# DLRM tower on one core: the last transfers spread over three queues, the first half's parts formed earlier, and 24 unread matmuls

## The chip, the core and the metric

The kernel runs on one core of one Trainium2 chip. A core has a matrix engine (PE, with its weight loads shown as PEld), a vector engine (DVE), a scalar engine (ACT), GpSimd (POOL) and a sync engine (SP), each with its own instruction queue. They meet through semaphores. Transfers are issued by SP, ACT or POOL and run on 16 DMA engines of the core. The metric is the device time of one execution in microseconds (us).

## The reference

For 2048 samples, 26 table rows of 128 numbers are looked up and stacked with a dense row of 128. All pairs of the 27 rows are multiplied (27 x 27 dot products per sample, upper triangle), and the result goes through three layers.

```
e = jnp.stack([tbl_0[ids[:, 0]], ..., tbl_25[ids[:, 25]]], axis=1)
combined = jnp.concatenate([dense_features[:, None, :], e], axis=1)      # 2048 x 27 x 128
interactions = jnp.einsum('bfd,bgd->bfg', combined, combined)
z = jnp.concatenate([dense_features, interactions[:, iu0, iu1]], axis=1)
h = jnp.concatenate([z, r_dense_features], axis=1)                       # 2048 x 607
h = jnp.maximum(h @ W_top1 + b_top1, 0.0)                                # 512
h = jnp.maximum(h @ W_top2 + b_top2, 0.0)                                # 256
y = h @ W_top3                                                           # 1
```

## The kernel before

The batch is worked off in 8 turns of 256 samples, each turn in two halves of 128 (index b). In a turn, ten small tables are looked up on PE by one-hot products (lines 296 and 297: the table's high part and its low part, each 128x256), sixteen tables are gathered by POOL with indirect transfers (line 275) and transposed on PE (line 312). The Gram products of a half (`gram`, line 333) go to two PSUM banks, psT and psG; ACT and DVE move them to `gsb` (lines 569 and 427, two copies per bank and engine).

From `gsb` the 27 x 27 products have to reach the layout in which layer 1 takes them: `spread_triple` (line 182) is one transfer inside SBUF, and nine of them per half fill `terms`. Their heights in partitions are 2, 5, 8, 11, 14, 18, 20, 24 and 26, with rows of 384 numbers (1,536 bytes). When all nine of a half have landed, ACT forms the high part of the half's terms (`high_terms`, line 574) and DVE the low part (`low_terms`, line 475). Layer 1 (lines 350, 351 and 355) takes high and low parts of both halves at once, in four chunks of twelve products each; ACT applies bias and relu (line 578), layer 2 (line 362) and layer 3 (line 370) follow, and ACT moves and stores the row `y`.

The layers of a turn run in the next turn, in among that turn's look-ups. Only for the last turn nothing follows that could cover them: after the last Gram products, the moves, the nine transfers, the high and low parts and the three layers stand one behind the other. Of the last turn's second half, SP issues transfers 0 to 4 and ACT transfers 5 to 8, ACT behind the move and the store of the turn before's `y`. The last turn's high parts of both halves stand behind these transfers on ACT, and the low parts of both stand behind the last moves on DVE.

What orders the work is the order in which each engine's instructions are written, and the semaphores `scalar_gram` and `vector_gram` (moves done), `spread_in` (transfers landed), `high_ready`, `low_ready` and `mlp_ready`/`mlp_moved`.

Of the kernel before, what the change touches and what calls it, by code (L numbers as in the profile page):

```python
# [7 lines left out]
TURNS = 8  # L8
SPAN = 2 * P
# [7 lines left out]
BLOCKS = 8  # L17
# [22 lines left out]
TRIPLES = len(HEIGHT)  # L40
# [5 lines left out]
HIDDEN1, HIDDEN2 = 512, 256  # L46
CHUNKS1, CHUNKS2 = HIDDEN1 // P, HIDDEN2 // P
STEPS = CHUNKS1 + CHUNKS2 + 1
MID = LOOKUPS - 3


# [4 lines left out]
def build(nc, dense_t, gather_ids, lookup_ids, gather_tables, lookup_tables, w_terms, b1, w2, b2, w3, out):  # L56
# [4 lines left out]
    with ExitStack() as ctx:  # L61
# [6 lines left out]
        def sem(name):  # L68
            return ctx.enter_context(nc.semaphore(name))
# [24 lines left out]
        table_high = [sbuf(f"table_high{t}", [P, BLOCKS, D], f32r) for t in range(LOOKUPS)]  # L94
# [31 lines left out]
        scalar_gram = sem("scalar_gram")  # L126
        vector_gram = sem("vector_gram")
        spread_in = [sem(f"spread_in{b}") for b in range(2)]
        high_ready = sem("high_ready")
        low_ready = sem("low_ready")  # L130
        mlp_ready = sem("mlp_ready")
# [2 lines left out]

        SPREAD = 16 * TRIPLES

        SP_TRIPLES = 5

        block = ctx.enter_context(nc.Block())

# [35 lines left out]
        def load_table(queue, n):  # L176
            queue.dma_start(item(n)[0], lookup_tables[n]).then_inc(item_in[n], 16)  # L177

        def spread_triple(queue, b, t):

            flat = "p j s -> p (j s)"
            queue.dma_start(terms[OFFSET[t]:OFFSET[t] + HEIGHT[t], b, 0:COLS, :].rearrange(flat),
                            gsb[ROWS * b:ROWS * b + HEIGHT[t], COLS * t:COLS * (t + 1), :].rearrange(flat))\
                 .then_inc(spread_in[b], 16)

        @block.sync
        def _(sp):
            def load_ids(turn, q, first=False):

                if q >= 2 or not first:  # L190
                    sp.wait_ge(ids_spread[q % 2], turn * BANK_LOADS[q % 2] + q // 2)
                n = min(2, LOOKUPS - 2 * q)
                sp.dma_start(ids[q % 2][:, 0:n, :],
                             lookup_ids[turn:turn + 1, 2 * q:2 * q + n, :].to_broadcast([P, n, SPAN]))\
                  .then_inc(ids_in[q % 2], 16)

            def load_dense(turn):
                sp.dma_start(terms[:, :, COLS, :],
                             dense_t[:, turn * SPAN:(turn + 1) * SPAN].rearrange("d (b s) -> d b s", b=2))\
                  .then_inc(dense_in, 16)  # L200

            def spread(turn, b, triples=TRIPLES):

                sp.wait_ge(scalar_gram, turn * 4 + 2 * b + 2)
                sp.wait_ge(vector_gram, turn * 4 + 2 * b + 2)
                for t in range(triples):
                    spread_triple(sp, b, t)

            load_ids(0, 0, True)
            sp.dma_start(idx[:, :, :], gather_ids).then_inc(idx_in, 16)  # L210
            load_table(sp, 0)
            load_ids(0, 1, True)
            for n in range(2, LOOKUPS):
                load_table(sp, n)
            load_ids(0, 2)
            load_dense(0)
            sp.dma_start(w2s[:, :, :], w2.rearrange("(k p) n -> p k n", p=P)).then_inc(constants_in, 16)
            sp.dma_start(w3s[:, :], w3).then_inc(constants_in, 16)
            sp.dma_start(b1s[:, :], b1).then_inc(constants_in, 16)
            sp.dma_start(b2s[:, :], b2).then_inc(constants_in, 16)  # L220
            load_ids(0, 3)
            load_ids(0, 4)
            load_ids(1, 1)
            load_ids(1, 0)

            sp.wait_ge(item_low, LOOKUPS)
            for j in range(TERMS):
                n = LOOKUPS + j
                sp.dma_start(item(n)[0], w_terms[:, j, :]).then_inc(item_in[n], 16)
            sp.dma_start(w_again, w_terms[:, TERMS, :]).then_inc(item_in[ITEMS - 1], 16)  # L230

            def ids_and_spreads(turn, more):
                if more:
                    load_ids(turn + 1, 0)
                    load_ids(turn + 1, 3)
                    load_ids(turn + 1, 2)
                spread(turn, 0)
                if more:
                    load_ids(turn + 1, 4)
                spread(turn, 1, TRIPLES if more else SP_TRIPLES)  # L240

            def one_turn(turn, more):
                if more:
                    load_ids(turn + 1, 1)

                sp.wait_ge(low_ready, turn * 2)
                load_dense(turn)
                ids_and_spreads(turn, more)

            load_ids(1, 3)  # L250
            load_ids(1, 2)
            spread(0, 0)
            load_ids(1, 4)
            spread(0, 1)
            for turn in range(1, TURNS):
                one_turn(turn, turn < TURNS - 1)

        @block.gpsimd
        def _(pool):
            pool.memset(ident[:, :], 0.0).then_inc(ident_zeroed, 1)  # L260
            pool.iota(row_number[:, :], pattern=[[1, BLOCKS]], base=0, channel_multiplier=BLOCKS,
                      allow_small_or_imprecise_dtypes=True)\
                .then_inc(row_number_ready, 1)
            pool.wait_ge(ident_zeroed, 1)
            pool.affine_select(out=ident[:, :], in_=ident[:, :], compare_op=ALU.not_equal, fill=1.0,
                               base=0, pattern=[[-1, P]], channel_multiplier=1).then_inc(ident_ready, 1)
            pool.wait_ge(idx_in, 16)
            for turn in range(TURNS):
                for b in range(2):
                    for s, table in enumerate(gather_tables):  # L270
                        k = s // PACK
                        if turn and s % PACK == 0:

                            pool.wait_ge(pack_ready, (turn - 1) * (2 * PACKS) + b * PACKS + k + 1)
                        pool.indirect_dma_start(  # L275
                            out=rows[b][:, s, :], out_offset=None, in_=table,
                            in_offset=bass.IndirectOffsetOnAxis(ap=idx[:, 2 * turn + b, s:s + 1], axis=0),
                        ).then_inc(gathered[b][k], 16)

        @block.tensor  # L280
        def _(pe):
# [115 lines left out]
            with pe.Fori(1, TURNS) as turn:  # L397
# [14 lines left out]
                gram(1)  # L412
                layer3(turn - 1)

            last_turn = TURNS - 1
            for c in range(CHUNKS1):
                layer1(last_turn, c)
# [19 lines left out]
        def _(dve):  # L437
# [13 lines left out]
            def pack(turn, b, k):  # L451
                dve.wait_ge(pack_ready, turn * (2 * PACKS) + b * PACKS + k + 1)
                dve.tensor_copy(*pack_places(b, k)).then_inc(vector_packs, 1)  # L453
# [44 lines left out]
            def one_turn(turn, more):  # L498
                for u in range(HOTS, LOOKUPS - 1):
                    make_onehot(turn, u)  # L500
                low_terms(turn - 1, 0)
                low_terms(turn - 1, 1)
                make_onehot(turn, LOOKUPS - 1)
                if more:
                    for u in range(HOTS):
                        make_onehot(turn + 1, u)
                gram(turn, 0)
                for k in V_PACKS[1]:
                    pack(turn, 1, k)
                gram(turn, 1)  # L510

            with dve.Fori(1, TURNS - 1) as turn:
                one_turn(turn, True)
            one_turn(TURNS - 1, False)
            low_terms(TURNS - 1, 0)
            low_terms(TURNS - 1, 1)

        @block.scalar
        def _(act):
# [49 lines left out]
                        last = move_gram(lambda to, of: act.activation(to, of, ACT.Copy), b, r, q)  # L569
                    last.then_inc(scalar_gram, 1)  # L570

            def high_terms(m, b):
                act.wait_ge(spread_in[b], m * SPREAD + SPREAD)
                act.activation(terms_high[:, b, :, :], terms[:, b, :, :], ACT.Copy).then_inc(high_ready, 1)  # L574

            def relu1(m, c):
# [6 lines left out]
                act.activation(h2[:, c, :], psM[c % 2][:, 0:SPAN], ACT.Relu, bias=b2s[:, c:c + 1])\  # L583
                   .then_inc(mlp_moved, 1)

            def store_y(m):
                act.wait_ge(mlp_ready, m * STEPS + STEPS)

                act.wait_ge(y_stored, m * 16 + 16)
                act.activation(y[:, :], psM[0][0:1, 0:SPAN], ACT.Copy).then_inc(mlp_moved, 1)  # L590
                act.wait_ge(mlp_moved, m * STEPS + STEPS)
                act.dma_start(out[:, bass.ds(m * SPAN, SPAN)], y[:, :]).then_inc(y_stored, 16)

# [36 lines left out]
            def one_turn(turn, more):  # L630
# [26 lines left out]
                    spread_ids(turn + 1, 2)  # L657
                relu2(turn - 1, 0)
                relu2(turn - 1, 1)
                gram(turn, 1)  # L660
                store_y(turn - 1)
                if not more:
                    act.wait_ge(vector_gram, turn * 4 + 4)
                    for t in range(SP_TRIPLES, TRIPLES):
                        spread_triple(act, 1, t)

            with act.Fori(1, TURNS - 1) as turn:
                one_turn(turn, True)
            one_turn(TURNS - 1, False)
            last_turn = TURNS - 1  # L670
            high_terms(last_turn, 0)
            high_terms(last_turn, 1)
            for c in range(CHUNKS1):
                relu1(last_turn, c)
            for c in range(CHUNKS2):
                relu2(last_turn, c)
            store_y(last_turn)
            act.wait_ge(y_stored, 16 * (TURNS + 1))

# [52 lines left out]
```

## Time and profile before

| | us |
|---|---|
| median of 3 runs | 379.16 (379.05 to 380.14) |
| the profiled execution | 379.17 |
| its span in the profile | 377.4 |
| outside of the span | 1.77 |
| PE busy | 339.9 |
| POOL busy | 253.0 |
| DVE busy | 253.2 |
| ACT busy | 186.0 |

The span is cut into work of the engines and waits. "Busy" counts an engine's instructions and leaves out the issuing of transfers by SP and ACT, which the rows mark SPq and ACTq; the gathers that POOL issues are counted as POOL's work. The clock of PE is shown as PEclk, a share of full speed: 1.00 is 2.4 GHz, 0.50 is 1.2 GHz. A row of a timeline gives start, length, engine, line, operation, output and inputs, and in brackets how long the engine was idle before and what released it.

### The profile page before, as it was taken

To read this page: it belongs to the slowest core of one execution; us is meant where nothing else is said; L and a number is where in the kernel's file an instruction comes from. 1 tells how busy PE (TensorE), PEld (TensorE's weight loads), DVE (VectorE), ACT (ScalarE), POOL (GpSimd) and SP (SyncE) were. 2 spreads that over 40 slices of the span, in tenths; PEclk is the share of its full clock that TensorE was granted. 3 is DMA by queue.
4 is the path that set the end of the run, shared out by engine and by line. 5 is a ranking of instruction groups with operands and counts; after the bars stand their busy time and mean duration, and the time that the engine had idled before them with its cause. 6 is when DMAs were issued, how large, how long until landed. Compare 5 with 4: busy or idle time off the path is not lost.

```text
span 377.4 us, 10081 instructions
## 1 busy us (share of the span) xinstructions
PE 339.9 (90%) x4128; PEld 323.7 (86%) x4128; DVE 253.2 (67%) x192; ACT 186.0 (49%) x335; POOL 253.0 (67%) x263
## 2 busy tenths in 40 slices
PE   0649758799999999999999999999999999999767
PEld 0649758699989998999999998999899999999565
DVE  3979793896739793896469773969389746933210
ACT  2546523456534744375445654474447543555322
POOL 2878877777777777777777777777777777760000
PEclk9988996899999999999999999999999999999969
DMA  7973263235143423334233523443333423220000
GB/s 243 399 227 99 81 206 100 79 82 151 54 104 96 125 77 102 83 80 138 68 96 95 146 55 100 101 119 78 99 86 82 135 68 97 65 63 13 13 17 0
DMA packets 22815, 38.89 MB, mean 103 GB/s; under 512 B 6920, under 2 KB 11664, under 8 KB 22800
## 3 DMA queue, kind: packets, MB, share of 16 engines
q1 hardware_dynamic: 14316, 21.24, 19.0%
q0 software_dynamic: 8192, 16.79, 16.8%
q10 hardware_dynamic: 292, 0.67, 0.5%
q8 instruction: 8, 0.13, 0.1%
q14 instruction: 7, 0.06, 0.0%
HBM read 35.52 MB, written 0.01 MB: 94 GB/s over the span
## 4 chain that ended last, share of the span: by engine, by line
PE 81%; DVE 7%; DMA 5%; issue 3%; SPq 2%; ACT 1%; ACTq 0%; DVEq 0%
PE psT L296 18%; PE psT L297 18%; PE psT L333 8%; PE psG L333 7%; PE psM L362 7%; PE psM L350 5%; PE psM L351 4%; DMA ids<-lookup_ids 4%; PE psM L355 4%; PE psT L312 4%; DVE onehot L446 4%; PE psG L312 3%; PE psM L370 2%; DVE table_low L471 2%; SPq L177 1%
## 5 line engine op out<-in xcount | busy, mean ns | idle before, releaser
L275 POOL DMA_INDIRECT rows<-tbl,idx x256 | 252.2, 985 | 84.3 <-issue 76.2
L446 DVE TENSOR_TENSOR onehot<-psI,row_number 128x2048 fp32r<-128x2048 f32 x80 | 178.6, 2282 | 38.6 <-ACT psI L529 25.4
L296 PE MATMUL psT<-onehot,table_high 128*128 128x256 f32 x640 | 162.1, 293 | 22.9 <-DVE table_low L471 14.0
L297 PE MATMUL psT<-onehot,table_low 128*128 128x256 f32 x640 | 159.2, 288 | 0.0
L296 PEld LDWEIGHTS psT<-onehot,table_high 128*128 128x128 f32 x640 | 126.3, 197 | 26.9 <-issue 18.8
L297 PEld LDWEIGHTS psT<-onehot,table_low 128*128 128x128 f32 x640 | 126.5, 198 | 0.0
L547 ACT ACTIVATE vecT<-psT 128x256 f32<-128x256 f32 x80 | 51.2, 643 | 69.7 <-PE psT L297 68.7
L427 DVE COPY gsb<-psT 27x432 f32<-27x432 f32 x32 | 19.4, 606 | 37.3 <-PE psT L333 36.8
L350 PE MATMUL psM<-terms_high,w_high 128*128 128x256 f32 x128 | 34.0, 296 | 6.5 <-ACT terms_high L574 6.5
L333 PEld LDWEIGHTS psT<-vecT 128*64 128x64 f32 x1024 | 32.6, 143 | 5.7 <-issue 3.4
L333 PE MATMUL psT<-vecT 128*64 128x54 f32 x1024 | 34.6, 228 | 1.9 <-DVE vecT L453 1.0
L529 ACT ACTIVATE psI<-ids 128x512 f32<-128x512 int32 x40 | 26.7, 668 | 15.9 <-DMA ids<-lookup_ids 15.9
L351 PE MATMUL psM<-terms_high,w_low 128*128 128x256 f32 x128 | 33.0, 289 | 0.0
L333 PE MATMUL psG<-vecT 128*64 128x54 f32 x1024 | 32.7, 222 | 0.0
L350 PEld LDWEIGHTS psM<-terms_high,w_high 128*128 128x128 f32 x128 | 25.4, 198 | 7.4 <-ACT terms_high L574 7.0
L333 PEld LDWEIGHTS psG<-vecT 128*64 128x64 f32 x1024 | 31.4, 138 | 0.0
L362 PE MATMUL psM<-h,w2s 128*128 128x256 f32 x128 | 30.2, 380 | 0.7 <-ACT h L578 0.7
L569 ACT ACTIVATE gsb<-psT 27x432 f32<-27x432 f32 x32 | 16.7, 521 | 28.5 <-PE psT L333 28.3
L578 ACT ACTIVATE h<-psM,b1s 128x256 f32<-128x256 f32 x32 | 15.1, 473 | 27.3 <-PE psM L355 27.3
L362 PEld LDWEIGHTS psM<-h,w2s 128*128 128x128 f32 x128 | 23.1, 190 | 3.4 <-ACT h L578 0.8
L351 PEld LDWEIGHTS psM<-terms_high,w_low 128*128 128x128 f32 x128 | 25.3, 198 | 0.0
L453 DVE COPY vecT<-psT 128x512 f32<-128x512 f32 x16 | 11.4, 716 | 18.7 <-PE psT L312 18.7
(33 smaller groups left out, 249.5 us busy)
## 6 DMA issues: line engine op xcount, KB each, us to landing
ids<-lookup_ids SPq DMA_DIRECT2D x40, 256.0 KB
rows<-tbl,idx POOLq DMA_INDIRECT x256
stage<-tbl SPq DMA_DIRECT2D x7, 512.0 KB, 12.7
stage<-w_terms SPq DMA_DIRECT2D x5, 256.0 KB, 2.7
gsb<-tbl SPq DMA_DIRECT2D x2, 512.0 KB, 8.2
terms<-dense_t SPq DMA_DIRECT2D x8, 128.0 KB, 2.5
terms<-gsb SPq DMA_DIRECT2D x15, 39.0 KB
terms<-gsb SPq DMA_DIRECT2D x15, 36.0 KB
```

Source lines behind the costliest of these rows:

```text
L275: pool.indirect_dma_start(out=rows[b][:, s, :], out_offset=None, in_=table, in_offset=bass.IndirectOffsetOnAxis(ap=idx[:, 2 * turn + b, s: ...
L296: pe.matmul(o, table_high[u][:, k, :], hot, start=k == 0, stop=False)
L297: last = pe.matmul(o, table_low[u][:, k, :], hot, start=False, stop=k == BLOCKS - 1)
L312: last = pe.transpose(pack_bank(b, k)[:, s * P:(s + 1) * P], rows[b][:, k * PACK + s, :], ident[:, :])
L333: last = pe.matmul(gram_banks(r)[64 * t:64 * t + 64, h, g * 2 * VECTORS:(g + 1) * 2 * VECTORS], vecT[:, at:at + 2, :].rearrange("d s v -> ...
L350: pe.matmul(o, w1_high[:, j, w], terms_high[:, :, j, :], start=j == 0, stop=False)
L351: pe.matmul(o, w1_low[:, j, w], terms_high[:, :, j, :], start=False, stop=False)
L362: last = pe.matmul(psM[c % 2][:, 0:SPAN], w2s[:, k, c * P:(c + 1) * P], h1[:, k, :], start=k == 0, stop=k == CHUNKS1 - 1)
L427: return move(gsb[ROWS * b:ROWS * b + VECTORS, :, at:at + PAIRS].rearrange("f v (h g) -> f v h g", h=2), gram_banks(r)[ROWS * q:ROWS * q + ...
L446: dve.tensor_tensor(onehot[u % HOTS][:, :, :], psI[n][:, u % 2, :].unsqueeze(1).to_broadcast([P, BLOCKS, SPAN]), row_number[:, :].unsqueez ...
L529: act.activation(psI[q % 2][:, 0:n, :], ids[q % 2][:, 0:n, :], ACT.Copy).then_inc(ids_spread[q % 2], 1)
L547: act.activation(vecT[:, :, 1 + GATHERS + u], psT[:, u % 2, 0:SPAN], ACT.Copy)\
```

## The change

Four things are changed, all in the last turn.

The nine transfers of the second half are issued by three queues instead of two: POOL issues 0 to 3 (2, 5, 8 and 11 partitions), ACT issues 5 and 6 (18 and 20), SP issues 4, 7 and 8 (14, 24 and 26). POOL's four count on a semaphore of their own, and the last `high_terms` waits for both semaphores.

On ACT, the two transfers stand ahead of the store of the turn before's `y` (its move, `move_y`, still stands ahead of them).

The first half's high part on ACT and low part on DVE stand ahead of the second half's moves, not behind them.

PE multiplies `table_high[0]` with `onehot[0]` 24 times (the same operands' shape as a look-up product, 128x256) into psM bank 1, between the end of the turn loop and layer 1 of the last turn. Nobody reads these products, and layer 1 overwrites the bank.

```diff
+WARM = 24
+        pool_spread_in = sem("pool_spread_in")
-        SP_TRIPLES = 5
+        ACT_TRIPLES, POOL_TRIPLES = [5, 6], [0, 1, 2, 3]
+        SP_TRIPLES = [t for t in range(TRIPLES) if t not in ACT_TRIPLES + POOL_TRIPLES]
...
-        def spread_triple(queue, b, t):
+        def spread_triple(queue, b, t, done=None):
...
-                 .then_inc(spread_in[b], 16)
+                 .then_inc(spread_in[b] if done is None else done, 16)
...
-                spread(turn, 1, TRIPLES if more else SP_TRIPLES)
+                spread(turn, 1, range(TRIPLES) if more else SP_TRIPLES)
...
+            pool.wait_ge(scalar_gram, 4 * TURNS)
+            pool.wait_ge(vector_gram, 4 * TURNS)
+            for t in POOL_TRIPLES:
+                spread_triple(pool, 1, t, pool_spread_in)
...
+            for n in range(WARM):
+                pe.matmul(psM[1][:, 0:SPAN], table_high[0][:, n % BLOCKS, :], onehot[0][:, n % BLOCKS, :],
+                          start=True, stop=True)
             last_turn = TURNS - 1
             for c in range(CHUNKS1):
                 layer1(last_turn, c)
...
                 for k in V_PACKS[1]:
                     pack(turn, 1, k)
+                if not more:
+                    low_terms(turn, 0)
                 gram(turn, 1)
...
-            low_terms(TURNS - 1, 0)
             low_terms(TURNS - 1, 1)
...
-            def high_terms(m, b):
-                act.wait_ge(spread_in[b], m * SPREAD + SPREAD)
+            def high_terms(m, b, last=False):
+                if last:
+                    act.wait_ge(spread_in[b], m * SPREAD + SPREAD - 16 * len(POOL_TRIPLES))
+                    act.wait_ge(pool_spread_in, 16 * len(POOL_TRIPLES))
+                else:
+                    act.wait_ge(spread_in[b], m * SPREAD + SPREAD)
...
                 relu2(turn - 1, 0)
                 relu2(turn - 1, 1)
+                if not more:
+                    high_terms(turn, 0)
                 gram(turn, 1)
+                move_y(turn - 1)
+                if not more:
+                    act.wait_ge(scalar_gram, turn * 4 + 4)
+                    act.wait_ge(vector_gram, turn * 4 + 4)
+                    for t in ACT_TRIPLES:
+                        spread_triple(act, 1, t)
                 store_y(turn - 1)
-                if not more:
-                    act.wait_ge(vector_gram, turn * 4 + 4)
-                    for t in range(SP_TRIPLES, TRIPLES):
-                        spread_triple(act, 1, t)
...
-            high_terms(last_turn, 0)
-            high_terms(last_turn, 1)
+            high_terms(last_turn, 1, True)
```

ACT at the end of the last turn, before, from the last pack of gathered rows to the first relu of layer 1:

```order
L560 ACTIVATE vecT<-psT 128x128x4 x2
L583 ACTIVATE h<-psM,b2s 128x256 x2
L569 ACTIVATE gsb<-psT 27x27x16 x2
L569 ACTIVATE gsb<-psG 27x27x16 x2
L590 ACTIVATE y<-psM 1x256
L592 DMA y_out<-y 1x256
L182 DMA terms<-gsb 18x384
L182 DMA terms<-gsb 20x384
L182 DMA terms<-gsb 24x384
L182 DMA terms<-gsb 26x384
L574 ACTIVATE terms_high<-terms 128x512 x2
L578 ACTIVATE h<-psM,b1s 128x256 x4
```

The same stretch of ACT after the change (lines of the changed kernel):

```order
L574 ACTIVATE vecT<-psT 128x128x4 x2
L601 ACTIVATE h<-psM,b2s 128x256 x2
L592 ACTIVATE terms_high<-terms 128x512
L583 ACTIVATE gsb<-psT 27x27x16 x2
L583 ACTIVATE gsb<-psG 27x27x16 x2
L608 ACTIVATE y<-psM 1x256
L185 DMA terms<-gsb 18x384
L185 DMA terms<-gsb 20x384
L612 DMA y_out<-y 1x256
L592 ACTIVATE terms_high<-terms 128x512
L596 ACTIVATE h<-psM,b1s 128x256 x4
```

One of the two high parts now stands ahead of the moves, two transfers are gone, and the store of `y` stands behind the two that are left.

SP's last rows before, which are its share of the second half's transfers:

```order
L182 DMA terms<-gsb 2x384
L182 DMA terms<-gsb 5x384
L182 DMA terms<-gsb 8x384
L182 DMA terms<-gsb 11x384
L182 DMA terms<-gsb 14x384
L61 UNCONDITIONAL_BRANCH
```

POOL's last rows after the change, behind its 256 gathers:

```order
L278 DMA rows<-tbl,idx 128x128 x256
L185 DMA terms<-gsb 2x384
L185 DMA terms<-gsb 5x384
L185 DMA terms<-gsb 8x384
L185 DMA terms<-gsb 11x384
L62 UNCONDITIONAL_BRANCH
```

SP's four lowest transfers went to POOL, where before nothing stood behind the gathers; SP keeps the one of 14 partitions and takes over the two highest, of 24 and 26, from ACT.

## Rows read from the trace of the kernel before

**Rows 1.** First line of the page.
```profile
span 377.4 us, 10081 instructions
```

**Rows 2.** Chain that ended last, 350 to 377.4: start, length, what.
```profile
356.12 0.64 SPq L182
...
357.58 0.72 SPq L182
...
359.14 2.33 DMA terms<-gsb
...
361.50 0.64 ACT terms_high L574
...
362.18 0.58 PE psM L350
...
366.43 0.12 PE psM L351
...
367.98 0.48 PE psM L355 x4
...
369.42 0.49 PE psM L355 x4
```

**Rows 3.** Timeline of ACT, 349 to 362.
```profile
350.93 0.47 ACT L583 ACTIVATE h<-psM,b2s 128x256 f32<-128x256 f32 x1 [1.25 <-PE psM L362]
353.01 1.05 ACT L569 ACTIVATE gsb<-psT 27x432 f32<-27x432 f32 x2 [1.60 <-PE psT L333]
...
355.89 0.37 ACT L590 ACTIVATE y<-psM 1x256 f32<-1x256 f32 x1
...
356.57 3.25 ACTq L182 DMA_DIRECT2D terms<-gsb  x4
359.87 0.63 ACT L574 ACTIVATE terms_high<-terms 128x512 fp32r<-128x512 f32 x1 [3.60 <-issue]
```

**Rows 4.** Timeline of DVE, 345 to 362.
```profile
353.02 1.23 DVE L427 COPY gsb<-psT 27x432 f32<-27x432 f32 x2 [3.96 <-PE psT L333]
354.82 1.23 DVE L427 COPY gsb<-psG 27x432 f32<-27x432 f32 x2 [0.57 <-PE psG L333]
```

**Rows 5.** Line 182 from 340 on: issue lengths in ns, minimum/median/maximum.
```profile
L182 SPq DMA_DIRECT2D terms<-gsb x14: 643/726/781, 342.5 to 359.1; - x14
L182 ACTq DMA_DIRECT2D terms<-gsb x4: 746/774/860, 356.6 to 359.0; - x4
```

**Rows 6.** Quarter-us stretches: length, busy times (instructions), PEclk, DMA share, GB/s.
```profile
350.25:350.50 0.25, 0.25 (x2) 0.22 (x2) 0.00 (x0) 0.00 (x0) 0.00 (x0) 1.00 0.08 19
...
361.00:361.25 0.25, 0.00 (x0) 0.00 (x0) 0.22 (x1) 0.00 (x0) 0.00 (x0) 0.50 0.05 12
...
339.00:339.25 0.25, 0.25 (x16) 0.25 (x14) 0.00 (x0) 0.00 (x0) 0.00 (x0) 1.00 0.05 16
```

**Rows 7.** POOL's gathers: the group's lengths in ns, and the last one.
```profile
L275 POOL DMA_INDIRECT rows<-tbl,idx x256: 940/944/1791, 8.0 to 337.0; - x128
...
336.97 0.94 POOL L275 DMA_INDIRECT rows<-tbl,idx  x1 [0.30 <-issue]
```

**Rows 8.** PE's last work ahead of its long wait, and stretches where PEclk changes.
```profile
354.70 1.02 PE L370 MATMUL psM<-h,w3s 128*1 128x256 f32 x4
...
359.25:359.50 0.25, 0.00 (x0) 0.00 (x0) 0.00 (x0) 0.00 (x0) 0.00 (x0) 0.52 0.15 31
...
366.00:366.25 0.25, 0.25 (x3) 0.25 (x3) 0.00 (x0) 0.00 (x0) 0.00 (x0) 0.83 0.00 0
```

**Rows 9.** Two shorter waits of PE early in the program, and PEclk after each.
```profile
18.16 0.36 PE L296 MATMUL psT<-onehot,table_high 128*128 128x256 f32 x1 [1.19 <-DVE table_low L471]
...
18.00:20.00 2.00, 1.84 (x15) 1.87 (x16) 2.00 (x2) 0.00 (x0) 1.70 (x2) 1.00 1.03 373
...
71.23 0.38 PE L296 MATMUL psT<-onehot,table_high 128*128 128x256 f32 x1 [2.69 <-ACT vecT L547]
...
72.50:75.75 3.25, 3.25 (x18) 3.25 (x17) 3.25 (x3) 1.12 (x2) 2.34 (x4) 0.51 0.24 65
```

More of the change, by code:

```diff
@@ L200, in load_dense, with spread @@
                   .then_inc(dense_in, 16)
-            def spread(turn, b, triples=TRIPLES):
+            def spread(turn, b, triples=range(TRIPLES)):
                 sp.wait_ge(scalar_gram, turn * 4 + 2 * b + 2)
                 sp.wait_ge(vector_gram, turn * 4 + 2 * b + 2)
-                for t in range(triples):
+                for t in triples:
                     spread_triple(sp, b, t)
@@ L584, in relu2, with move_y @@
                    .then_inc(mlp_moved, 1)
-            def store_y(m):
+            def move_y(m):
                 act.wait_ge(mlp_ready, m * STEPS + STEPS)
@@ L590, in store_y @@
                 act.activation(y[:, :], psM[0][0:1, 0:SPAN], ACT.Copy).then_inc(mlp_moved, 1)
+            def store_y(m):
                 act.wait_ge(mlp_moved, m * STEPS + STEPS)
@@ L676, in _ @@
                 relu2(last_turn, c)
+            move_y(last_turn)
             store_y(last_turn)
```

## The prediction

> **What bounds the kernel now.** I read the page's head for the span, then the chain of waits from 350 us to the end, since all of the change lies there, then the timelines of the engines that the chain names, and last the granted clock of PE.
>
> The span is 377.4 us [rows 1], and the profiled execution took 379.17, so 1.77 lie outside; the median is 379.16, and the sum below is made against 379.17. Whatever the chain gains or loses in the tail of the last turn shows in the time one for one, because nothing follows that could take it up.
>
> The chain [rows 2] runs so: SP begins its five transfers of the second half at 356.12, just after DVE's last move ends at 354.82 + 1.23 = 356.05 [rows 4]. The third begins at 357.58, the fifth at 359.14, and 2.33 after that the last transfer has landed. ACT forms the second half's high part at 361.50 (0.64), PE begins layer 1 at 362.18. Layer 1 ends about 369.91 (its last four products begin at 369.42 and last 0.49). So from the last move to layer 1 there are 6.1 us in which PE has nothing to do: its last product before is that of layer 3, done at 354.70 + 1.02 = 355.72 [rows 8].
>
> That wait costs a second time. PEclk falls from 1.00 to 0.50 near 359.3 and comes back near 366.1 [rows 8], so layer 1 runs its first 3.9 us at 1.2 GHz. A chunk of layer 1 at full clock takes 369.42 - 367.98 = 1.44 [rows 2]; four are 5.76, and the first product's late start adds some 0.2. It took 369.91 - 362.18 = 7.73. The lost clock costs about 1.8 here.
>
> Two things can therefore be had: the transfers' landing earlier than 361.47, and the 1.8 of the clock.
>
> **The first half's parts, formed earlier.** On ACT the high part of the first half now stands ahead of the moves. ACT is free at 350.93 + 0.47 = 351.40 and its next move begins at 353.01 after 1.60 of idling [rows 3]; the part takes 0.63. It needs the first half's nine transfers: their last bytes moved before 350.50 [rows 6], and from the last bytes to the start of the reader there are about 0.3 (bytes until about 361.2, ACT at 361.50 [rows 2, 6]), so they are in at about 350.8. ACT: 351.40 to 352.03. DVE's low part, over the same 128x512 numbers, I put at 0.7 by ACT's 0.63; it then runs from 352.1 to 352.8 in DVE's idle 3.96 ahead of 353.02 [rows 4]. Only 0.2 is left there; if it were overrun, the 0.57 that DVE idles between its two moves [rows 4] takes up as much again before the last move shifts. Both edits cost nothing, and by themselves gain nothing: before, the first half's high part ran from 359.87 to 360.50 [rows 3], while ACT waited for transfers until 361.50.
>
> **ACT's and SP's share.** ACT's move of `y` ends at 356.26 [rows 3] and its two transfers follow at once, without the store's issue: at 0.77 each [rows 5] with 0.04 between, the second begins at 357.1. It lands, with SP's 2.33 from issue to landing, at 359.5. The store follows and nobody waits for it. SP issues three: the third begins at 357.58 as before [rows 2]. It is now the largest; before, the largest was ACT's last, begun near 359.0 and landed by 361.47, so 2.45 at most. SP's share is in at 357.58 + 2.4 = 360.0. If these two were all, the landing would be 1.5 earlier. Before, SP had two issues more (2 x 0.78) behind the third, and this is what leaves the path.
>
> **POOL's share is the unknown.** The trace has no plain transfer issued by POOL. POOL is free: its last gather ended at 336.97 + 0.94 = 337.91 [rows 7], so at 356.1 it wakes with nothing ahead of its four. Let one take b on POOL, with the 0.30 of issue ahead of it that the gathers show [rows 7]. For the landing I take the last gather: it ended at 337.91 and its bytes went until about 339.1 [rows 6], 1.2 later, and 0.3 for the semaphore as above. So POOL's share is in at 356.1 + 4 x (0.30 + b) + 1.5 = 358.8 + 4b.
>
> Bounds on b: from above the gather, 0.94 on the same engine and the same kind of queue [rows 7], which gives 362.6. From below a step as long as SP's, (357.58 - 356.12) / 2 = 0.73 [rows 2], or b = 0.43, which gives 360.5; under b = 0.3 SP's own 360.0 ends last and POOL no longer matters. The longer gathers, up to 1.79 [rows 7], come where much else moves; nothing else does here, so I leave them out of the forecast. I take b = 0.6: the gather is the nearest row, and two thirds of it because a gather names 128 rows and these four transfers 26 together. That gives 361.2, 0.27 earlier than 361.47, and POOL takes the place of SP at the end of the chain.
>
> The Trainium skill, "DMA: Bandwidth & Descriptors", section "Anatomy of one DMA — SWDGE (gpsimd) path", says that many descriptors can be emitted before their number shows in the cost. By that the small transfers would cost what a gather costs, and the sum would be that of the second rival below; no run here shows it yet.
>
> **The 24 products.** They have the shape of a look-up product and at full clock begin 0.12 apart, as those of layer 1 do [rows 2]: 2.9 us, from 355.8 to about 358.7, in PE's wait. They delay nothing, since layer 1 begins at about 361.2 + 0.7 = 361.9. They shorten PE's wait from 6.46 to 3.2. Is that enough? Early in the program PE waited 1.19 and stayed at 1.00 afterwards; it waited 2.69, took up work at 71.23 at full clock, and fell to 0.50 from about 72.5 for 3.25 us, all of them busy [rows 9]. So a wait of 2.69 lost the clock, after the work had begun again. With 3.2 I expect it lost again, for about 3.25 of work, which costs 1.6 against 1.8 now: a gain of 0.2.
>
> **The sum.** 379.17 - 0.27 (landing) - 0.2 (clock) = 378.7. For b from 0.48 to 0.8 (landing at 360.7 to 362.0) it is 378.2 to 379.5.
>
> **Rivals.**
>
> A. POOL is cheap and the clock holds. With b at SP's step or less the landing is at 360.0 to 360.7 and layer 1 begins at 360.7 to 361.4: PE waits 2.0 to 2.7, between the 1.19 that held the clock and the 2.69 that lost it [rows 9]. If it holds, 379.17 - (0.8 to 1.47) - 1.8 = 375.9 to 376.6. For it: four transfers of few rows ought to be less work than a gather. Against it: the one row near that wait lost the clock. If POOL is cheap and the clock is lost all the same, 377.5 to 378.2. And if b is as I take it and the clock holds over 3.2, 379.17 - 0.27 - 1.8 = 377.1.
>
> B. POOL's four become the new end and the time grows. The place is the last `high_terms` on ACT, which waits for them; the price is 4b. At the gather's 0.94 the landing is at 362.6, 1.1 later than now, PE waits 4.5, the clock is lost as before, and the time is 379.17 + 1.1 - 0.2 = 380.1. The change is slower than before from 358.8 + 4b = 361.7, that is from b = 0.72, and by over 0.3% from b = 1.0. For it: the only transfers that POOL issues in the trace have this price in the median and a minimum of 0.940 [rows 7], hardly spread, as a fixed cost would be.
>
> C. That the change doesn't do what it says, with the first half's parts late: if its transfers landed 1 us later than I read, the moves on ACT would slip and with them everything. ACT's 1.60 less 0.63 takes up the first 1.0. I give it no chance of its own.
>
> **How the numbers follow.** The forecast (b near 0.6, clock lost) 0.40; A with the clock held 0.22; A with the clock lost 0.16; b as forecast with the clock held 0.06; B 0.16. A measurement here can tell about 0.3%, 1.14 us, from no change: faster is below 378.0, slower above 380.3. Faster: 0.22 + 0.06 + 0.14 of the 0.16 = 0.42. Slower: 0.12 of B's 0.16, where b is past 1.0. The same: 0.46. The range leaves out the best end of A and the worst of B: 376.1 to 380.4.
>
> **What would show it.** In the timeline of the changed kernel: POOL's four rows and their starts, 0.9 apart in the forecast, 0.73 or less in A, 1.24 or more in B. What the last high part on ACT waited for, and its start: 361.2 in the forecast, 360.0 to 360.7 in A, 362.6 in B. Whether PEclk shows 0.50 anywhere after 358, and for how long: if layer 1 takes about 6.0 us in place of 7.73, the clock held and the forecast is wrong by 1.6. And ACT's and DVE's first-half parts should stand between 351.4 and 352.8, with the moves where they were.

## The result and the profile after

The changed kernel takes 376.54 us (median of 14 runs, 375.05 to 378.25) against 379.11 for the kernel before in the same series (377.35 to 380.29): a ratio of 0.9934, interval 0.9916 to 0.9951. It is faster by 2.6 us. The profiled execution took 377.77 us with a span of 375.9, so it is one of the slower of the 14; what goes with the 3 us between the runs of one kernel is shown further down.

The chain that ended last in the changed kernel, in the stretch that answers to [rows 2] (start, length, what):

```profile
355.49 0.62 DVE gsb L440
...
356.16 0.58 issue
356.74 1.57 POOL terms L185 x3
358.31 1.92 DMA terms<-gsb
...
360.32 0.64 ACT terms_high L592
...
361.00 0.39 PE psM L358
361.38 0.12 PE psM L359
...
362.87 0.21 PE psM L358
...
366.00 0.12 PE psM L359
...
369.15 3.69 PE psM L370 x16
```

POOL stands where SP stood in [rows 2]: after DVE's last move POOL needs 0.58 until its first transfer, three follow each other in 1.57, and the fourth has landed 1.92 after its start, at 360.23. Before it was 361.47. Layer 1 begins at 361.00 in place of 362.18, and its first products now come 0.12 apart, but from 362.4 to 365.8 they come 0.21 apart: the clock was lost after the work had begun.

The same line's transfers, grouped by the engine that issues them (lengths in ns, minimum, median and maximum, first and last start), to be read against [rows 5]:

```profile
L185 SPq DMA_DIRECT2D terms<-gsb x12: 668/732/777, 342.6 to 357.8; - x12
L185 POOL DMA_DIRECT2D terms<-gsb x4: 497/526/561, 356.7 to 358.3; - x4
L185 ACTq DMA_DIRECT2D terms<-gsb x2: 757/814/871, 356.2 to 357.1; - x2
```

The four on POOL are the shortest of all.

ACT, DVE and PE in the changed kernel's timeline, to be read against [rows 3, 4, 8]:

```profile
351.37 0.62 ACT L592 ACTIVATE terms_high<-terms 128x512 fp32r<-128x512 f32 x1
353.07 1.05 ACT L583 ACTIVATE gsb<-psT 27x432 f32<-27x432 f32 x2 [1.08 <-PE psT L341]
...
360.32 0.63 ACT L592 ACTIVATE terms_high<-terms 128x512 fp32r<-128x512 f32 x1 [3.99 <-DMA terms<-gsb]
```
```profile
352.02 0.69 DVE L488 TENSOR_TENSOR terms_low<-terms,terms_high 128x512 fp32r<-128x512 f32 x1 [2.90 <-ACT terms_high L592]
353.08 1.23 DVE L440 COPY gsb<-psT 27x432 f32<-27x432 f32 x2 [0.37 <-PE psT L341]
```
```profile
355.71 3.13 PE L426 MATMUL psM<-onehot,table_high 128*128 128x256 f32 x24
361.00 0.39 PE L358 MATMUL psM<-terms_high,w_high 128*128 128x256 f32 x1 [2.15 <-ACT terms_high L592]
```

The first half's parts fit into the idle time ahead of the moves, and the moves start where they did (353.07 and 353.08 after, 353.01 and 353.02 before, with the Gram products 0.06 later too). The products take up 3.13 of PE's wait and leave 2.15.

Stretches of the changed kernel with the clock (length, busy times, PEclk, DMA share, GB/s):

```profile
361.50:362.25 0.75, 0.75 (x9) 0.75 (x8) 0.17 (x1) 0.00 (x0) 0.00 (x0) 1.00 0.00 0
...
362.50:365.75 3.25, 3.25 (x17) 3.25 (x17) 0.00 (x0) 0.76 (x2) 0.00 (x0) 0.50 0.00 0
```

To compare tails without what happened earlier in a run, I take the stretch from the first product of the second half's second Gram bank to the end of the last move of `y`, both from the chain, and call it the tail. It was 375.81 - 352.90 = 22.91 before and 374.41 - 352.96 = 21.45 after, in these two profiles. The gain of 1.46 is made of the landing, 1.30 nearer to the Gram products (361.47 - 352.90 = 8.57 before, 360.23 - 352.96 = 7.27 after), 0.22 in layer 1 (7.73 before, 7.51 after), and 0.06 given back in the start of layer 1. That is less than the 2.6 between the medians. So the experiments had to tell how much the landing is worth, how much the products are, and what differs from run to run.

### The profile page after: what moved, and what is told of

Its sections match the earlier page's. It is cut to its first block, busy times and chain, and to the rows that moved or that the text cites. A ratio compares the mean times of both kernels' runs of the same rounds, so it can differ in the third digit from the quotient of the medians.

```text
span 375.9 us, 10132 instructions
## 1 busy us (share of the span) xinstructions
PE 342.9 (91%) x4152; PEld 326.3 (87%) x4152; DVE 253.2 (67%) x192; ACT 186.0 (49%) x335; POOL 255.2 (68%) x267
## 4 chain that ended last, share of the span: by engine, by line
PE 80%; POOL 10%; issue 3%; DMA 3%; DVE 1%; ACT 1%; SPq 0%; ACTq 0%; POOLq 0%
PE psT L304 18%; PE psT L305 18%; POOL rows L278 10%; PE psT L341 8%; PE psG L341 8%; PE psM L370 7%; PE psM L358 5%; PE psM L363 4%; PE psM L359 4%; PE psT L320 4%; PE psG L320 3%; PE psM L378 2%; DMA idx<-gather_ids 2%; DMA rows<-tbl,idx 1%; DMA terms<-gsb 1%
```

## The experiments

Two theories stood at the start. **L**: the gain is the landing, and the products bring little. **C**: the products carry about half of it, by saving the clock in part of the runs.

**No products.**

```diff
-WARM = 24
+WARM = 0
```

> The changed kernel without its 24 products; everything else as changed. Theory L (the gain is the earlier landing, 361.47 to 360.23 in the two profiles, and the products bring little because the clock was lost all the same): about 1.4 us under the kernel before in the same runs, that is at most 0.4 us over the changed kernel; in the profile the landing stays near 360.2, layer 1 begins near 361.0 and takes 7.5 to 7.8 us. Theory C (the products carry about half of the median gain of 2.5 us, by saving the clock in part of the runs): 1.0 to 1.5 us over the changed kernel, so only about 1.2 us under the kernel before. In both the products move no other instruction.

Measured: 378.15 us, ratio to the kernel before 0.9984 (0.9961 to 1.0007). By the ratios three quarters of the gain (0.9934 against 0.9984) are gone without the products, more than either theory said; the two intervals together leave room for anything from a third to all of it, so L is ruled out and the size is not fixed. Its chain and clock:

```profile
358.04 1.85 DMA terms<-gsb
...
359.98 0.64 ACT terms_high L592
...
369.66 3.69 PE psM L370 x16
```
```profile
360.66 0.58 PE L358 MATMUL psM<-terms_high,w_high 128*128 128x256 f32 x1 [5.14 <-ACT terms_high L592]
```
```profile
359.00:359.25 0.25, 0.00 (x0) 0.00 (x0) 0.00 (x0) 0.00 (x0) 0.00 (x0) 0.83 0.65 158
360.75:365.75 5.00, 5.00 (x24) 5.00 (x25) 0.58 (x1) 0.47 (x1) 0.00 (x0) 0.50 0.00 0
```

The landing is as early as in the changed kernel (359.89, 7.19 after the second bank's start), but layer 1 now lies at 1.2 GHz for its first 5 us and more, where in the kernel before it did so for 3.9. From the first product of layer 1 to the first of layer 2 it is 369.66 - 360.66 = 9.00, against 370.55 - 362.18 = 8.37 before. The clock fell during the wait (near 359.2, before near 359.3) and came back near 366.0 (before 366.1): where the clock falls inside the wait, work that starts earlier only does more of itself at half clock. An earlier landing alone hands about half of its 1.4 back here: the tail is 22.22, 0.7 shorter than before.

**The products alone, 24 and 48.** The kernel before with nothing but the products ahead of the last layer 1:

```diff
+            for n in range(24):      # 48 in the second kernel
+                pe.matmul(psM[1][:, 0:SPAN], table_high[0][:, n % BLOCKS, :], onehot[0][:, n % BLOCKS, :],
+                          start=True, stop=True)
             last_turn = TURNS - 1
```

> The kernel before with the 24 products and nothing else of the change. They end near 358.7, the terms come as before (last high part at 361.5, layer 1 at 362.2), so PE waits about 3.4 us. Theory L: the clock is lost once more, 0 to 0.4 us under the kernel before. Theory C: 0.7 us or more under the kernel before, since the products shift the loss out of busy time in part of the runs.

> The kernel before with 48 products in its wait and nothing else of the change: they last from 355.7 to about 361.7, so PE waits about 0.5 us for layer 1. Theory W (what counts is the length of the wait that the products leave, and the clock by itself is worth what layer 1 loses, 1.8 us): about 1.5 to 2.2 us under the kernel before, with the landing where it was and PEclk at 1.00 after 350; 24 products left 3.4 us of wait and gained nothing. Rival (the products work only together with the earlier landing): within 0.5 us of the kernel before.

Measured: 24 products 378.92 us, ratio 0.9996 (0.9976 to 1.0016); 48 products 377.38 us, ratio 0.995 (0.9931 to 0.9969). PE in the two timelines, 24 first:

```profile
361.33 0.39 PE L350 MATMUL psM<-terms_high,w_high 128*128 128x256 f32 x1 [3.42 <-ACT terms_high L577]
```
```profile
361.67 0.39 PE L350 MATMUL psM<-terms_high,w_high 128*128 128x256 f32 x1 [0.54 <-ACT terms_high L577]
```

and the clock in layer 1, again 24 first:

```profile
362.50:365.50 3.00, 3.00 (x16) 3.00 (x16) 0.00 (x0) 0.47 (x1) 0.00 (x0) 0.50 0.00 0
```
```profile
361.75:367.50 5.75, 5.75 (x48) 5.72 (x48) 0.59 (x1) 1.43 (x3) 0.00 (x0) 1.00 0.00 0
```

With 24 a wait of 3.42 is left and the clock is lost once more, here 1.2 us after layer 1 has begun, and the kernel gains nothing that can be measured, as L had it; with 48 a wait of 0.54 is left, all 48 products of layer 1 run at full clock, and the tail is 21.22 in place of 22.91. So the clock alone is worth 1.7 us, where the prediction read 1.8 from the trace, and it takes no earlier landing to have it: the rival that the products work only together with the landing falls. The expectations call it theory W that the length of the wait which the products leave decides on the clock; these two runs agree with it.

**Fewer and more products in the changed kernel: 8, 32, 40.**

```diff
-WARM = 24
+WARM = 8      # 32, 40
```

> The changed kernel with 8 products in place of 24: they end near 356.9, PE waits about 4.0 us. Theory W: the clock is lost in nearly all runs, so the time is that of no products, 378.15 median, 1.5 us over the changed kernel. If the number of products and not the wait mattered (a little activity is enough): within 0.5 us of the changed kernel.

> The changed kernel with 32 products: they end near 359.8, PE waits about 1.2 us, the length of the early wait of 1.19 us after which the clock held. Theory W: as with 40 products (375.85 and 375.67 medians), 0.3 to 0.7 us under the changed kernel's median of all its runs (376.2), no stretch of 0.50 after 350. If the clock is lost after 1.2 us in part of the runs: single runs over 377.

> The changed kernel with 40 products in place of 24: at 0.12 us each they last from 355.7 to about 360.6, so PE waits about 0.4 us for the terms instead of 2.15. Both theories say that the clock then stays at 1.00 through layer 1, which takes about 6.0 us in place of 7.51 in the changed kernel's profile, so its profile ends about 1.5 us earlier. Theory C in its strong form (24 products save the clock already in half of the runs): the median falls by 0.7 us or less against the changed kernel; theory L (24 products hardly save it): by 1.3 to 1.7 us. If the clock falls all the same, a wait of 2.15 us was not its cause.

Measured: 8 products 377.48 us (ratio 0.9957, 0.994 to 0.9974), 32 products 376.15 (0.9933, 0.9905 to 0.9961), 40 products 375.85 (0.9921, 0.9893 to 0.9948). With 8 the wait was 3.98, layer 1 began at 0.50, and the tail was 22.28, that of no products (22.22), though the median is 0.9 over the changed kernel's in that series (376.55) where 1.5 was expected; with 32 it was 1.16 and with 40 it was 0.27, and the clock stayed. With 40 no run was over 376.75. With 32 one of eight was, at 378.88. It has no trace of its own, but its mean granted clock is on record: 0.968, against 0.977 to 0.982 in the other seven. So it lost more of the clock than they did; whether in the tail is open.

**Two queues again**, with products and earlier parts kept:

```diff
-        ACT_TRIPLES, POOL_TRIPLES = [5, 6], [0, 1, 2, 3]
+        ACT_TRIPLES, POOL_TRIPLES = [5, 6, 7, 8], []
...
-            pool.wait_ge(scalar_gram, 4 * TURNS)
-            pool.wait_ge(vector_gram, 4 * TURNS)
...
-                    act.wait_ge(pool_spread_in, 16 * len(POOL_TRIPLES))
```

> The changed kernel with the transfers of the second half on SP (0 to 4) and ACT (5 to 8) again; the 24 products, the earlier first-half parts and the store of y behind the transfers stay. The landing should go back to about 361.2 (SP's fifth issue begins near 359.2; ACT's four begin near 356.2 in place of 356.57), 1.0 us later than the 360.23 of the changed kernel, and PE waits about 3.2 us. Theory L: about 1.0 us over the changed kernel, by the landing alone. If POOL's queue brings nothing by itself (transfers share the same engines and end together anyway): within 0.3 us of the changed kernel.

Measured: 378.15 us, ratio 0.9979 (0.9956 to 1.0002), 1.6 over the changed kernel's 376.54. The profile has the landing at 361.29, 8.27 after the second bank's start (353.02) against 7.27: 1.0 later, as expected. But it is 0.30 earlier than in the kernel before (8.57), with the same two queues. What moved is ACT's share, now ahead of the store of `y`:

```profile
356.25 3.25 ACTq L185 DMA_DIRECT2D terms<-gsb  x4
```

Its first transfer stands 3.23 after the bank's start in place of 3.67 [rows 3], SP's fifth 6.19 in place of 6.24. So of the 1.30 by which the change brings the landing forward, 1.0 belongs to the third queue and 0.3 goes with the store's new place; no run has the store's place alone. The chain puts the landing down to SP's fifth in both profiles, but it is ACT's share that moved with it.

The profile also shows what I did not expect: PE waited 3.09 and the clock held through layer 1.

```profile
361.99 0.39 PE L356 MATMUL psM<-terms_high,w_high 128*128 128x256 f32 x1 [3.09 <-ACT terms_high L589]
```
```profile
362.00:368.00 6.00, 5.99 (x48) 5.79 (x48) 0.66 (x1) 1.43 (x3) 0.00 (x0) 1.00 0.00 0
```

The runs reach from 375.46 to 380.03, wider than those of any kernel whose wait was under 1.2 or over 5, and the mean granted clock of a run goes with its time, from 0.986 in the fastest to 0.968 in the slowest. That at this length of wait some runs lose the clock in the tail and others keep it, and that the 0.6 beyond the landing's 1.0 come from there, fits but is not shown: only the profiled run shows its tail.

**Six transfers on POOL**, one on ACT, two on SP:

```diff
-        ACT_TRIPLES, POOL_TRIPLES = [5, 6], [0, 1, 2, 3]
+        ACT_TRIPLES, POOL_TRIPLES = [6], [0, 1, 2, 3, 4, 5]
```

> The changed kernel with six transfers on POOL (0 to 5; 2, 5, 8, 11, 14 and 18 partitions), one on ACT (6) and two on SP (7, 8). If a transfer on POOL costs 0.52 us whatever its rows, POOL's last begins at 356.74 + 5 x 0.52 = 359.3 and lands 1.9 later at 361.2, 1.0 us after the changed kernel's landing: POOL is the end of the chain, as the prediction's rival B put it with a larger price, and PE's wait after the 24 products is 3.2 us, so the time comes out at least 1.0 us over the changed kernel. If the cost grows with the rows, the two larger ones take 0.6 us or more and the landing is later still. If POOL is not the end: landing at 360.3 and no change.

```profile
L185 POOL DMA_DIRECT2D terms<-gsb x6: 502/516/555, 356.1 to 358.7; - x6
```
```profile
356.15 2.56 POOL terms L185 x5
358.71 1.70 DMA terms<-gsb
```

Measured: 377.79 us, ratio 0.9963 (0.9935 to 0.9992). Six transfers of 2 to 18 partitions take 502 to 555 ns: the price doesn't grow with the rows. The landing is 360.41 - 352.37 = 8.04 after the second bank's start, 0.8 later than with four. POOL is the end of the chain here too, and two more transfers cost 2 x 0.52, less 0.2 that the last one lands sooner (1.70 in place of 1.92). The tail is 20.74, 0.8 over the changed kernel's at held clock, while the medians of the same series lie 2.1 apart (375.67 for the changed kernel): three of the ten runs had a mean clock of 0.968, where the changed kernel's six had 0.977 or more.

**Three on each queue, 40 products.**

```diff
-WARM = 24
+WARM = 40
...
-        ACT_TRIPLES, POOL_TRIPLES = [5, 6], [0, 1, 2, 3]
+        ACT_TRIPLES, POOL_TRIPLES = [3, 5, 6], [0, 1, 2]
```

> Three transfers on each queue (POOL 0 to 2, ACT 3, 5 and 6, SP 4, 7 and 8) and 40 products; the parts as changed. POOL's last begins near 357.8 and lands at 359.7; SP's last begins near 357.6 and ACT's near 357.9, both landing at 359.9 to 360.1. So the landing is 0.2 to 0.3 us earlier than with four on POOL, PE's wait after the products is near 0, and the clock stays at 1.00: 0.1 to 0.4 us under the kernel with 40 products and four on POOL (375.85 median), about 3.3 us under the kernel before.

```profile
356.42 0.90 ACTq L185
357.36 0.75 ACTq L185
358.14 2.29 DMA terms<-gsb
```

Measured: 375.67 us, ratio 0.9899 (0.9875 to 0.9923). The landing moved from POOL's fourth to ACT's third transfer and is no earlier: 360.43 - 353.19 = 7.24 against 7.27. ACT's first issue begins only after the move of `y`, and its last needs 2.29 to land. So the balance of the change was already level; the expected 0.2 to 0.3 did not come.

**First half's parts back behind the transfers.**

```diff
-                if not more:
-                    low_terms(turn, 0)
...
+            low_terms(TURNS - 1, 0)
             low_terms(TURNS - 1, 1)
...
-                if not more:
-                    high_terms(turn, 0)
...
+            high_terms(last_turn, 0)
             high_terms(last_turn, 1, True)
```

> The changed kernel with the first half's high part on ACT and low part on DVE back behind the second half's moves and transfers; queues and products as changed. ACT waits 3.99 us for the landing in the changed kernel's profile, and the first half's high part takes 0.63, DVE's low part 0.69: theory N (they are hidden either way): within 0.4 us of the changed kernel, high part of the first half near 358.6, the last high part still near 360.3. Rival F (formed ahead they free ACT or DVE when it matters): 0.6 us or more over the changed kernel, with the last high part later than 360.6.

```profile
357.08 0.63 ACT L591 ACTIVATE terms_high<-terms 128x512 fp32r<-128x512 f32 x1 [2.28 <-issue]
358.81 0.63 ACT L591 ACTIVATE terms_high<-terms 128x512 fp32r<-128x512 f32 x1 [1.10 <-DMA terms<-gsb]
```

Measured: 375.98 us, ratio 0.9919 (0.9904 to 0.9935); the changed kernel beside it had 375.67. The first half's part ends at 357.71, 1.0 ahead of the landing at 358.73. Forming it earlier brings nothing that can be measured. By these rows it would begin to matter if ACT issued two transfers more at 0.8 each, an estimate that no run tried.

**The changed kernel twice more**, as a base for the others (no edit).

> The changed kernel itself once more, on the same chip as the three others of this call, so that they have a base: about 2.5 us under the kernel before. By the theory that the 24 products save the clock in some runs and not in others, depending on where the fall of the clock would come, this profile may show layer 1 with 0.50 for a stretch (7.5 us) or without (6.0 us).

> The changed kernel once more, as the base on this chip and as a third profile of it: in the first the clock fell 1.4 us after layer 1 had begun and cost 1.7 us, in the second it did not fall. Theory W: the median is 2.3 to 3.5 us under the kernel before, with some runs over 377; the stretch from the second Gram bank to the end is 20.0 us if the clock held and 21 to 21.5 if it fell.

Measured: 375.67 us (ratio 0.9902, 0.9876 to 0.9928) and 376.55 (0.9933, 0.9911 to 0.9955). In both profiles PE waited 2.16, as in the first, and in both the clock held. The second of them:

```profile
362.75:368.50 5.75, 5.75 (x48) 5.66 (x48) 0.53 (x1) 1.42 (x3) 0.00 (x0) 1.00 0.00 0
```
```profile
354.57 1.89 PE psG L341 x64
```

The tail is 19.96 in both. But this one's second Gram bank begins at 354.57 where the other's begins at 352.04: 2.5 us lost before the tail. In the early turns PE waits too and loses its clock there [rows 9]. The same 60 us in both, this one first (the number behind the fifth count is PEclk):

```profile
20.00:80.00 60.00, 45.40 (x481) 42.76 (x481) 45.86 (x36) 27.60 (x46) 46.59 (x45) 0.80 0.43 127
```
```profile
20.00:80.00 60.00, 44.10 (x501) 41.92 (x500) 48.02 (x37) 28.86 (x49) 46.65 (x44) 0.89 0.43 126
```

The code of these turns is the same, and in both profiles the clock was full from 80 us on. The mean clock of every single run is on record, too: of 30 runs of the changed kernel, the 14 with 0.982 or more took 373.84 to 376.22, the 16 with 0.977 or less 375.90 to 378.25. So the spread of the runs goes with the clock that they lose, early or in the tail; which of the two it was, only a profile tells.

All profiles together; "layer 1" is from its first product to the first of layer 2, "tail" as above, both from the chain. The medians come from four series, in which the kernel before took 379.11, 378.96, 379.42 and 379.12, so tails compare better than medians:

| kernel | products | PE's wait | layer 1 | tail | median |
|---|---|---|---|---|---|
| before | 0 | 6.46 | 8.37 | 22.91 | 379.11 |
| landing earlier, no products | 0 | 5.14 | 9.00 | 22.22 | 378.15 |
| changed, 8 products | 8 | 3.98 | 9.07 | 22.28 | 377.48 |
| before, 24 products | 24 | 3.42 | 8.14 | 22.70 | 378.92 |
| two queues | 24 | 3.09 | 6.66 | 20.89 | 378.15 |
| six on POOL | 24 | 2.93 | 6.67 | 20.74 | 377.79 |
| changed, first profile | 24 | 2.15 | 8.15 | 21.45 | 376.54 |
| changed, second and third | 24 | 2.16 | 6.67, 6.66 | 19.96, 19.96 | 375.67, 376.55 |
| changed, parts late | 24 | 2.18 | 6.65 | 19.97 | 375.98 |
| changed, 32 products | 32 | 1.16 | 6.67 | 19.93 | 376.15 |
| before, 48 products | 48 | 0.54 | 6.67 | 21.22 | 377.38 |
| changed, 40 products | 40 | 0.27 | 6.67 | 19.99 | 375.85 |
| three each, 40 products | 40 | 0 | 6.67 | 19.87 | 375.67 |

Layer 1 takes 6.67 with the clock, 8.14 and 8.15 where the clock fell after layer 1 had begun, and 8.37 to 9.07 where it had fallen in the wait, with nothing between. At held clock the landing is worth 21.22 - 19.96 = 1.26 and the clock 1.69; both together 2.95, the distance from 22.91 to 19.96. Theory L falls, since the products carry more than the landing; theory C has the right half, but neither had seen that the earlier landing without products gives back 0.6. That is so where the clock falls in the wait (22.91 against 22.22 and 22.28). Where it falls after layer 1 has begun, the landing keeps its whole worth: 22.70 for 24 products in the kernel before, 21.45 in the changed kernel's first profile. A wait of 1.2 or less kept the clock in every profile (four), one of 3.4 or more lost it in every profile (four). Between 2.1 and 3.1 the length doesn't decide: five profiles kept it and the first of the changed kernel, with 2.15 where three others had 2.16 to 2.18, lost it. So theory W holds outside of this stretch and not within it; what decides there is open.

More products than 24 are therefore a small gain at most: of 30 runs of the changed kernel 10 were over 377 (median 376.2), of the 12 with 40 products none (median 375.7, highest 376.8). The intervals of the two overlap.

## Why the prediction was right in its range and wrong in its likeliest case

The range, 376.1 to 380.4, held the 376.54. The likeliest case, 378.7, did not come: what came is rival A, with the clock kept in some runs and lost in others. That the median lies in the range is owed to rival A, which the range took in; the path of the forecast itself failed at POOL's share and, through it, at the clock.

- **What bounds the kernel and what can be had**: right. The tail's gains showed in the time one for one (1.46 in the tail and 1.40 in the time between the first two profiles), and both sizes were read well: at most 1.5 for the landing (1.26 to 1.30 came), 1.8 for the clock (1.69).
- **The first half's parts at nothing**: right, shown by putting them back (375.98 against 375.67). ACT's part stood at 351.37 to 351.99, DVE's at 352.02 to 352.71, as worked out, and the moves stayed, so that rival C did not come.
- **ACT's and SP's share in at 360.0**: not told apart by the changed kernel's own chain, where POOL ends last; three on each queue landed 7.24 after the second bank's start, about where the 360.0 would be (7.1).
- **POOL's share**: the term that was mis-sized. I took 0.6 for a transfer and 0.30 of issue ahead of each, 0.9 apart, by the gather as the nearest row [rows 7]. They came 0.52 apart with nothing between, and 0.58 stood once ahead of the first: 356.16 + 0.58 + 3 x 0.52 + 1.92 = 360.2 in place of 361.2. My lower bound, a step as long as SP's, was not low enough. The landing, 1.5 after the instruction's end, was right (1.92 after its start is 1.4 after its end).
- **The gather's price as a rule for small transfers** (rival B, and the sentence of the Trainium skill beside it, "DMA: Bandwidth & Descriptors", section "Anatomy of one DMA — SWDGE (gpsimd) path"): the mechanism of B is there, POOL is the end of the chain, and two more transfers on it made the landing 0.8 later. Its price was wrong. Among these transfers the number of rows made no difference (2 to 18 partitions, 502 to 555 ns), as the Trainium skill has it there, but the gather's 0.944 does not carry over.
- **The 24 products**: the step failed through the landing. With layer 1 at 361.00 the wait was 2.15, not 3.2, between the 1.19 and the 2.69 of [rows 9], where the prediction had left the answer open for A. It goes both ways there. When the clock was lost, as in the first profile, it went as [rows 9] had shown: a fall 1.4 after the work had begun, for 3.4 us, and the profiled 377.77 is A's case with a lost clock (377.5 to 378.2). When it held, the tail is shorter by 1.5. The rule behind the step, that 3.2 loses the clock because 2.69 had lost it once, was not safe either: with two queues a wait of 3.09 kept it, in the one profile there is, while 3.42 lost it.
- **What the prediction did not have**: that an earlier landing is worth only half where the clock falls in the wait all the same (22.91 to 22.22). It priced landing and clock as independent terms; there they are not.

## What to carry to other kernels

Where PE waits in a tail and loses its clock, moving the end of the wait forward can put more of the work into the slow stretch; fill the wait and shorten it together, and make the filling long enough to leave little of the wait (here 1.2 us and less kept the clock in all four profiles). A queue that stands idle at the end can be worth more than its price in another use suggests: measure a transfer of the kind that is to be moved (here 0.52 us, where the gather's row led to 0.9). When the runs of one kernel differ by as much as the effect, compare the same stretch in the profiles and not the totals.

## What the runs showed of the hardware

A plain transfer inside SBUF took 0.50 to 0.56 us of POOL whatever its 2 to 18 partitions, less than the 0.64 to 0.90 that SP and ACT needed to issue theirs, and the next followed at once; a gather on the same engine took 0.94 and 0.30 more before the next. In the chains POOL's last transfer landed 1.70 to 1.96 after its start, the last of SP or ACT 2.07 to 2.34 after; they differ in height, so that the queue makes the difference is not shown. From DVE's last move to its first transfer POOL took 0.58, after 18 us of idling. PE's clock fell while PE was fully busy, 1.4 us after a wait of 2.15, and a wait of 2.16 left it untouched in two other profiles of the same kernel.
